# Window expansion in row-phase order with whole-run weights and four-line stores; sampled units loaded a pair earlier; own images kept by phase

**Trace summary.** One profiled execution on the slowest core, in us unless ns is written; L12 is line 12 of the kernel. 1 busy time (PEld: TensorE's weight loads), 2 busy tenths in 40 slices (PEclk: granted clock), 3 DMA queues, 4 the chain that ended last, 5 costly groups with the idle time before them and its releaser, 6 DMA issues. The chain is left out here.

```text
span 3404.5 us, 40665 instructions; the slowest of 8 cores (3368.0 to 3404.5 us)
## 1 busy us (share of the span) xinstructions
PE 2604.0 (76%) x15312; PEld 1196.8 (35%) x15312; DVE 1491.2 (44%) x2472; ACT 953.2 (28%) x1864; POOL 814.7 (24%) x839
## 2 busy tenths in 40 slices
PE   3799999969899945344444342999999989898979
PEld 2688888857644412111111110221222212121212
DVE  8265565546210010000001432666767766666652
ACT  6222221221223200000000121554545544444420
POOL 3111111110000000000000311554545545454532
PEclk9999999979999977666777766999999999999989
DMA  3011101135398878777889798565767666666631
GB/s 100 26 44 41 35 32 35 59 113 181 94 286 287 289 166 164 120 113 126 130 140 54 138 151 198 117 146 130 155 134 156 151 143 132 141 140 145 146 91 52
DMA packets 284282, 434.11 MB, mean 128 GB/s; under 512 B 112324, under 2 KB 195800, under 8 KB 263864
## 3 DMA queue, kind: packets, MB, share of 16 engines
q10 hardware_dynamic: 64768, 213.08, 31.3%
q1 hardware_dynamic: 212152, 196.17, 24.8%
q0 software_dynamic: 7168, 22.26, 2.0%
HBM read 371.45 MB, written 55.79 MB: 125 GB/s over the span
## 5 line engine op out<-in xcount | busy, mean ns | idle before, releaser
L1948 DVE SCALAR_TENSOR_TENSOR smp_picked<-ready_picks,ready_column,smp_line 128x512 f32<-128x512 bf16 x1024 | 706.5, 743 | 337.4 <-PE smp_line L1836 317.6
L1897 ACT ACTIVATE smp_away<-smp_t 128x512 int32<-128x512 f32 x1024 | 556.1, 595 | 540.9 <-PE smp_t L1797 485.9
L2016 POOL TENSOR_SCALAR smp_near<-smp_away 128x1024 f32<-128x1024 int32 (+1 forms) x544 | 546.5, 1008 | 465.9 <-ACT smp_away L1897 429.9
L1836 PE MATMUL smp_line<-smp_near,smp_columns 64*64 64x512 f32 x4096 | 574.9, 633 | 81.2 <-POOL smp_near L2016 64.2
L294 PE MATMUL att_proj<-feats_coarse,att_w_coarse 128*128 128x512 f32 x768 | 306.3, 399 | 19.0 <-POOL att_w_fine L480 19.0
L296 PE MATMUL att_proj<-feats_fine,att_w_coarse 128*128 128x512 f32 x768 | 300.4, 391 | 0.0
L295 PE MATMUL att_proj<-feats_coarse,att_w_fine 128*128 128x512 f32 x768 | 299.9, 391 | 0.0
L1063 PE MATMUL exp_acc<-window_w,window_mix 128*128 128x512 f32 x256 | 147.7, 743 | 194.1 <-DVE exp_mixed L1078 177.5
L1846 PE MATMUL smp_value_ps<-smp_picked,ready_fold 128*32 128x512 f32 x2048 | 277.9, 615 | 1.0 <-DVE smp_picked L1948 1.0
L1083 DVE TENSOR_TENSOR exp_y<-exp_mixed,window_pixels 128x512 f32<-128x512 f32 x32 | 35.4, 1107 | 550.3 <-DMA attended<-exp_y 550.1
L1063 PE MATMUL exp_acc<-exp_w,window_mix 128*128 128x512 f32 x256 | 136.8, 695 | 150.4 <-DVE exp_mixed L1078 129.2
(11 more groups left out here) (218 smaller groups left out, 2701.4 us busy)
## 6 DMA issues: line engine op xcount, KB each, us to landing
ready_picks<-planes ACTq DMA_DIRECT2D x248, 512.0 KB, 8.2
win_slots<-in_Wv_w_dram SPq DMA_DIRECT2D x64, 1024.0 KB
exp_w<-in_Wout_w_dram ACTq DMA_DIRECT2D x16, 2048.0 KB
window_w<-in_Wout_w_dram ACTq DMA_DIRECT2D x14, 2048.0 KB
planes<-off_out ACTq DMA_DIRECT2D x16, 640.0 KB, 10.6
attended<-exp_y SPq DMA_DIRECT2D x128, 66.0 KB, 18.0
off_x_in<-attended SPq DMA_DIRECT2D x8, 1056.0 KB
ln_x<-in_tokens_dram SPq DMA_DIRECT2D x16, 512.0 KB
```

The lines of the kernel that those rows point to most:

```text
L1836: last = pe.matmul(lines[i][half * SIDE:(half + 1) * SIDE, :], columns[slot][d, :], by[d, half, :], start=True, stop=True)
L1897: act.activation(to[:, half, :], t[:], ACT.Abs, scale=ONE).then_inc(away_done, 1)
L1948: dve.scalar_tensor_tensor(picked[(PAIR * tile + i) % (2 * GROUP)][:].rearrange("p (r x) -> p r x", r=PHASES), picks[m // LOADED][:, i, m ...
L2016: pool.tensor_scalar(to, by, -1.0 / ONE, 1.0, ALU.mult, ALU.add).then_inc(near_done, 1)
```

**Old kernel.**

| | us |
|---|---|
| median of 3 runs | 3415.37 (3407.78 to 3418.31) |
| profiled execution, device time | 3406.28 |
| its span, slowest core (core 1) | 3404.5 |
| spans of the 8 cores | 3368.0 to 3404.5 |

**Reference program.**

```python
# x: 32 images x 16 channels x 64 x 64; 4 windows of 32 x 32 per image, 8 heads
pfh = _heads(pf)                                    # patch features, per window
wfeat = _merge(einsum('...hnv,...hvd->...hnd', diag_scaled, pfh))
wf = _merge(wf) @ Wout_w                            # (128 windows x 1024) @ (1024 x 16384)
wfeat = wfeat + wf
out = wfeat.reshape(b, WN, WN, WS, WS, C).transpose(0, 5, 1, 3, 2, 4).reshape(b, C, SZ, SZ)
x = out + x                                         # "attended"
...
off = conv2d(x, W_ref) + b_ref                      # offsets: 4 fields per channel, mirrored, and the centre
coords = offs + base
samp = _grid_sample_zeros(x, coords[..., 0], coords[..., 1])
scr = samp.transpose(3, 4, 0, 1, 2).reshape(B, Hh, Ww, Cc, KE)
x = einsum('bhwck,ck->bhwc', scr, W_ws) + b_ws + x
x = conv2d(relu(conv2d(x, w1, b1)), w2, b2) + x     # twice, with weights of their own
```

**Change tried.**

- **Expansion.** The rows are done in the order of their phase (`rows_by_phase`), so that four rows in turn are four joined lines of `attended` of one phase. `Wout_w` is laid out on the host so that a row's slice is one run of 16 KB per partition. DVE writes `y` for four lines at a time with the two windows of a line side by side, in four adds of 32 partitions per row in place of one of 128; a store takes four whole padded lines (1,056 bytes) of 32 images, so there are 16 stores in place of 128. The patch features are loaded per row (2 KB pieces, ring of four) in place of four rows at once.
- **Sampling.** A unit is loaded in the pair before the one that weighs it; the first unit is weighed in pair 18, not 17, so 14 units are weighed there and 18 in `finish_images`.
- **Own images.** The core's sampled images get a DRAM buffer of their own, by phase, written as whole runs. The image that sampling reads is then in order of phase, and constants (`spread`, `centre_w`, a new `centre_x`) are permuted to fit; an image pair is loaded by four DMAs in place of one.

```diff
-            for row, t in enumerate(w_first):
-                sp.dma_start(t[:], w_out[:, row * ROW:(row + 1) * ROW].rearrange("(h p) n -> p h n", p=P)
-                             ).then_inc(w_first_loaded, 16)
+            for n, t in enumerate(w_first):
+                sp.dma_start(t[:].rearrange("p h n -> p (h n)"), w_out[n]).then_inc(w_first_loaded, 16)
...
+def rows_by_phase():
+
+    return [line - 1 for r in range(PHASES) for line in range(r or PHASES, WIN_SIDE + 1, PHASES)]
+
+
 def expand_windows(nc, xw, wf_t, kept, w_out, w_first, w_first_loaded, patches, attended):
     with ExitStack() as ctx:
@@ -1018,86 +1022,89 @@
         P = nc.NUM_PARTITIONS
         HEAD_ROWS = WIN_SIDE // HEADS
         FIRST = len(w_first)
+        ORDER = rows_by_phase()
+        ROWS = len(ORDER)
+        LINES = 4
+        TILES = ROWS // LINES
+        OWN_RING = 4
         w = [*w_first, *(sb(f"w{s}", [P, HEADS, ROW]) for s in range(2))]
         RING = len(w)
-        own = [sb(f"own{s}", [P, HEAD_ROWS * ROW]) for s in range(2)]
+        own = [sb(f"own{s}", [P, ROW]) for s in range(OWN_RING)]
         mixed = [sb(f"mixed{s}", [P, ROW]) for s in range(2)]
-        y = [sb(f"y{s}", [P, CH, WIN_SIDE + 2]) for s in range(2)]
+        y = [sb(f"y{s}", [WINS // 2 * BATCH, CH, LINES, PAD]) for s in range(2)]
         acc = [ctx.enter_context(nc.psum_tensor(f"exp_acc{s}", [P, ROW], F32)) for s in range(2)]
         w_loaded = [sem(f"w_loaded{s}") for s in range(RING)]
-        own_loaded = [sem(f"own_loaded{s}") for s in range(2)]
+        own_loaded = [sem(f"own_loaded{s}") for s in range(OWN_RING)]
         y_stored = [sem(f"y_stored{s}") for s in range(2)]
         acc_done, mixed_done, y_done, sides_zero = sem("acc_done"), sem("mixed_done"), sem("y_done"), sem("sides_zero")
-        ROWS = HEADS * HEAD_ROWS
-        STORED = 16 * WINS
+        STORED = 16 * 2
         windows = patches.rearrange("(b w x) d -> w b (x d)", b=BATCH, w=WINS)
         block = ctx.enter_context(nc.Block())
         @block.scalar
         def _(act):
-            for row in range(ROWS):
-                if row % HEAD_ROWS == 0:
-                    h = row // HEAD_ROWS
-
-                    since(act, mixed_done, (h - 1) * HEAD_ROWS)
-                    act.dma_start(own[h % 2][:], windows[:, :, row * ROW:(row + HEAD_ROWS) * ROW]).then_inc(own_loaded[h % 2], 16)
-                if row >= FIRST:
-
-                    since(act, acc_done, row + 1 - RING)
-                    act.dma_start(w[row % RING][:], w_out[:, row * ROW:(row + 1) * ROW].rearrange("(h p) n -> p h n", p=P)
-                                  ).then_inc(w_loaded[row % RING], 16)
+            def load_own(n):
+                row = ORDER[n]
+
+                since(act, mixed_done, n - OWN_RING + 1)
+                act.dma_start(own[n % OWN_RING][:], windows[:, :, row * ROW:(row + 1) * ROW]).then_inc(own_loaded[n % OWN_RING], 16)
+
+            for n in range(FIRST):
+                load_own(n)
+            for n in range(FIRST, ROWS):
+
+                since(act, acc_done, n - RING + 1)
+                act.dma_start(w[n % RING][:].rearrange("p h n -> p (h n)"), w_out[n]).then_inc(w_loaded[n % RING], 16)
+                load_own(n)
         @block.tensor
         def _(pe):
-            for row in range(ROWS):
-                s = row % 2
-                if row < FIRST:
+            for n in range(ROWS):
+                s, k = n % 2, n % RING
+                if n < FIRST:
                     pe.wait_ge(w_first_loaded, FIRST * 16)
                 else:
-                    k = row % RING
-                    pe.wait_ge(w_loaded[k], (row // RING + (k >= FIRST)) * 16)
-
-                since(pe, mixed_done, row - 1)
+                    pe.wait_ge(w_loaded[k], (n // RING + (k >= FIRST)) * 16)
+
+                since(pe, mixed_done, n - 1)
                 for h in range(HEADS):
-                    last = pe.matmul(acc[s][:], wf_t[:, h, :], w[row % RING][:, h, :], start=h == 0, stop=h == HEADS - 1)
+                    last = pe.matmul(acc[s][:], wf_t[:, h, :], w[k][:, h, :], start=h == 0, stop=h == HEADS - 1)
                 last.then_inc(acc_done, 1)
         @block.vector
         def _(dve):
             for s in range(2):
-                dve.memset(y[s][:, :, 0:WIN_SIDE + 2:WIN_SIDE + 1], 0.0).then_inc(sides_zero, 1)
-            for row in range(ROWS):
-                s, h = row % 2, row // HEAD_ROWS
-                if row % HEAD_ROWS == 0:
-                    dve.wait_ge(own_loaded[h % 2], (h // 2 + 1) * 16)
-                dve.wait_ge(acc_done, row + 1)
-
-                since(dve, y_done, row - 1)
-                at = row % HEAD_ROWS * ROW
-                dve.scalar_tensor_tensor(mixed[s][:], own[h % 2][:, at:at + ROW], kept[:, h:h + 1], acc[s][:],
-                                         ALU.mult, ALU.add).then_inc(mixed_done, 1)
-
-                since(dve, y_stored[s], row // 2 * STORED)
-                dve.wait_ge(mixed_done, row + 1)
-                dve.tensor_tensor(y[s][:, :, 1:1 + WIN_SIDE].rearrange("p h c -> p c h"),
-                                  mixed[s][:].rearrange("p (c h) -> p c h", h=CH),
-                                  xw[:, row * ROW:(row + 1) * ROW].rearrange("p (c h) -> p c h", h=CH), ALU.add
-                                  ).then_inc(y_done, 1)
+                dve.memset(y[s][:, :, :, 0:PAD:PAD - 1], 0.0).then_inc(sides_zero, 1)
+            for n, row in enumerate(ORDER):
+                s, h, t, line = n % 2, row // HEAD_ROWS, n // LINES, n % LINES
+                dve.wait_ge(own_loaded[n % OWN_RING], (n // OWN_RING + 1) * 16)
+                dve.wait_ge(acc_done, n + 1)
+                dve.scalar_tensor_tensor(mixed[s][:], own[n % OWN_RING][:], kept[:, h:h + 1], acc[s][:], ALU.mult, ALU.add
+                                         ).then_inc(mixed_done, 1)
+                if line == 0:
+
+                    since(dve, y_stored[t % 2], t // 2 * STORED)
+                dve.wait_ge(mixed_done, n + 1)
+                for v in range(WINS):
+                    of, to, col = slice(v * BATCH, (v + 1) * BATCH), v // 2 * BATCH, 1 + v % 2 * WIN_SIDE
+                    last = dve.tensor_tensor(y[t % 2][to:to + BATCH, :, line, col:col + WIN_SIDE].rearrange("p h c -> p c h"),
+                                             mixed[s][of].rearrange("p (c h) -> p c h", h=CH),
+                                             xw[of, row * ROW:(row + 1) * ROW].rearrange("p (c h) -> p c h", h=CH), ALU.add)
+                last.then_inc(y_done, 1)
         @block.sync
         def _(sp):
             sp.wait_ge(sides_zero, 2)
-            for row in range(ROWS):
-                s = row % 2
-                sp.wait_ge(y_done, row + 1)
-                for v in range(WINS):
-                    right = v % 2
-                    col, line = right * (WIN_SIDE + 1), row + 1 + v // 2 * WIN_SIDE
-                    sp.dma_start(attended[:, line % PHASES, :, line // PHASES, col:col + WIN_SIDE + 1],
-                                 y[s][v * BATCH:(v + 1) * BATCH, :, right:right + WIN_SIDE + 1]).then_inc(y_stored[s], 16)
+            for t in range(TILES):
+                first = ORDER[t * LINES] + 1
+                sp.wait_ge(y_done, (t + 1) * LINES)
+                for v in range(2):
+                    at = (first + v * WIN_SIDE) // PHASES
+                    sp.dma_start(attended[:, first % PHASES, :, at:at + LINES, :].rearrange("b c g w -> b c (g w)"),
+                                 y[t % 2][v * BATCH:(v + 1) * BATCH].rearrange("p c g w -> p c (g w)")).then_inc(y_stored[t % 2], 16)
             for s in range(2):
-                sp.wait_ge(y_stored[s], ROWS // 2 * STORED)
+                sp.wait_ge(y_stored[s], TILES // 2 * STORED)
...
                     for r in range(PHASES):
+                        sp.dma_start(own_images[:, r].rearrange("n g w -> n (g w)"), strip[r][0:OWN_IMAGES]
+                                     ).then_inc(own_stored, 16)
                         sp.dma_start(own[:, r:PHASE_ROWS * PHASES:PHASES, :],
-                                     strip[r][:].rearrange("p (g w) -> p g w", w=PAD)).then_inc(own_stored, 16)
+                                     strip[r][OWN_IMAGES:FULL].rearrange("p (g w) -> p g w", w=PAD)).then_inc(own_stored, 16)
...
     per_channel = BATCH // PAIR
-    return OWN_CH * per_channel - (per_channel + 1)
+    return OWN_CH * per_channel - (per_channel + 2)
...
-    def image_of(self, q, own):
-
-        return [(self.image[q % 2][:], own[q * PAIR:(q + 1) * PAIR, 1:1 + SIDE, 1:1 + SIDE])]
+    def image_of(self, q, own_images):
+
+        loads = []
+        for i in range(PAIR):
+            n, at = q * PAIR + i, i * SIDE
+            whole = (PHASES - 1) * (SIDE // PHASES)
+            loads.append((self.image[q % 2][at:at + whole, :], own_images[n, 1:PHASES, 0:SIDE // PHASES, 1:1 + SIDE]))
```

(71 more changed lines are left out.)

**After the run.** The edit saved 12.6% of the run time.

The changed kernel takes 2991.51 us (median of 4 runs, 2978.61 to 3137.82), the kernel before 3416.84 us (median of 4). The ratio is 0.8743 with a 95% interval of 0.87 to 0.8785: 425 us less. (The highest of the four runs had the cores of one die at a lower clock and is not compared, nor is a run of 3170.07 us in experiment 1, for the same reason.) The forecast was 3050 us with a range from 2995 to 3120 us, so the time lies 3.5 us under the range.

A forecast was written before the change was run, and what follows sets the result against it. The prediction took small pieces (132-byte stores, 2 KB weight pieces) to bound the expansion. It summed 3415 - 340 (expansion) - 30 (earlier unit load) + 3 (finish) to 3048 us and predicted 3050 us, 8 times in 10 between 2995 and 3120 us.

The forecast's parts named there:

- Step 1: Expansion: 132-byte stores and 2 KB weight pieces bound it; taking both away saves about 340 us of about 677 us.
- 300 us for the bytes: Expansion: 84 million bytes take 277 us at 288 GB/s, estimated as 300 us since features and stores go slower.
- 35 us for the end: End of the expansion: the last adds, stores and the next stage's first load take some 35 us.
- Step 2: Sampling: an earlier load of units saves 30 us of near 38 us; the unit moved to the finish costs about 3 us.
- Step 3: Sampling's own images: storing them by phase changes next to nothing; no time was given to it.
- The strongest way to the other side: Expansion stays at 130 GB/s (646 us), limited by bytes in flight; sampling gains nothing: about 3420 us; slower given 0.01.

The follow-up runs named there:

- experiment 1: The changed kernel with Wout_w laid out and loaded in 2 KB pieces as before, all else kept: 3013.76 us in the profiled one of two runs.

**Why the prediction was wrong, and where it was right.**

**The main cause of the 425 us: the small stores of the expansion.** In the kernel before, the expansion stored its rows with 128 DMAs in 65,536 pieces of 132 bytes. With only the weights laid out in 16 KB runs the kernel took 3395.6 us and the expansion 642 us (673 us before); with everything but that layout it took 3013.8 us and the expansion 353 us. So the stores of four joined lines, with the new order of rows that they need, bring 320 us of the stage, and the weights' layout brings 17 us behind them (31 us where it comes alone). The stores lacked throughput, not buffers: with eight buffers in place of two in the kernel before, the expansion still took 665 us, and at its end, where only stores were left, the 16 DMA engines were full and moved 27 GB/s. At that rate the 8.65 million bytes of the image take 8.65 MB / 27 GB/s = 0.32 ms, which is what joining the lines saved: the engines' time for the small stores came on top of their time for the weights. The Trainium skill, "DMA: Bandwidth & Descriptors", section "Specifications", asks for transfers of 512 bytes or more for full rate and says that smaller ones are done as read-modify-write; the 27 GB/s of this trace agree that such stores are slow, though no run shows the mechanism.

**Step 1, the expansion saves 340 us by small pieces taken away: right in size, half right in cause.** It saved 337 us (mean of the cores). The estimate was 300 us for the bytes and 35 us for the end; on the slowest core the last matmul began 308 us after the first and the next stage 30 us later, with the engines 0.86 busy at 273 GB/s. The prediction put stores and weight pieces side by side, but 2 KB weight pieces beside the joined stores still move at 251 GB/s. That they went slowly in the kernel before is thus put down to the stores, whose packets filled the same engines.

**Step 2, an earlier load of the units (the samples that GpSimd weighs) saves 30 us, the finish gives back 3 us: right in kind, but 20 us in place of 30.** With the units loaded in the pair that weighs them again, sampling took 20 us more and the finish 3 us less, and the kernel 3020.3 us against 2991.5 us. GpSimd's waits for samples (102 us before) are gone after. Two things were left out. Part of what made pairs with units slow was the image load, below. And the early load has a price of its own: PE now waits 29 us in pairs 17-31 for the coordinates that sampling loads (mean of the cores), where it waited 0.4 us in the kernel before and nothing with the late load put back.

**Step 3, own images by phase change next to nothing: wrong, and this is the step that put the time out of the range.** The prediction gave no reason for it. With the core's own images kept as before and the rest changed, the kernel took 3069.7 us against 2991.5 us, 78 us more. It has two parts:

- *51 us in sampling.* The kernel before loaded a pair of images with one DMA whose outermost dimension is the 2 images. Its 32 KB look like no load to speak of, and hardly anything waits for this load itself (1.7 us in the later pairs). But two other loads of every pair came late beside it: the picks, which DVE needs next, and the coordinates, which PE needs next. With the one load put back, DVE waited 12 times for picks, 19.3 us in 530 us (16 us in the first 16 pairs in the mean of the cores, against 0.4 us in the changed kernel), and pairs without units took 33.8 us in place of 32.6 us. The same waits stood in the trace of the kernel before, 16.8 us for picks and 13.2 us for coordinates in its pairs without units, and the prediction did not price them. Splitting the load alone, with all else of the buffer as before, brought sampling from 1136 to 1066 us (one DMA for each image) and 1063 us (four DMAs), and the wait for picks to 2 us or less (mean of the cores, first 16 pairs). The packets in flight set the loads apart: in a pair without units, at most 4 packets of 256 bytes (mean over these pairs) were in flight at once with the one load, against 11 to 12 when each image has a DMA of its own. The reading that fits is that the one load sat on few DMA engines and held up what the picks and coordinates had on those; the trace does not name the engine of a packet, so this is not shown. The place of the buffer has no part in it: with phases in one common buffer sampling took 1089 us, as in the changed kernel. Nor did the order of the lines make the one load slow, since the split loads keep the old order too. The Trainium skill, "DMA: Bandwidth & Descriptors", section "Why a DMA increments its semaphore by 16 and not by 1", says that the outermost dimension that is not 1 decides on how many engines a DMA runs, the largest number up to 16 that divides it on both sides: 2 for the 2 images. The trace agrees as far as it goes, with the 4 packets in flight. By the same rule, two of the changed kernel's four loads would run on 3 engines only, as their outermost dimension is 3 phases; the 6.5 packets in flight and the pairs with units at 35.6 us, against 34.1 to 34.3 us for loads of 48, 16 or 64 lines, agree with it, but these kernels differ in the order of the lines as well, and no run parts the two. So the change took only part of what is to be had: some 20 us of sampling are left, if line-wise loads can be had together with the new writes, which no run tried.
- *Some 20 us in the offset stage.* The strips of the core's own channels and images were written in 8,704 pieces of 264 bytes; the change writes half of them as 256 whole runs. The stage took 204.8 us after and 221.5 us before, and 223.9 to 227.2 us in the three kernels that kept the small pieces. PE's wait for its input in that stage is 122.6 us with the small pieces put back and 102.5 us in the changed kernel (slowest core of each). Of the work in this stage, these writes are what parts the kernels with the long stage from those with the short one, so they are the cause; that it is by the engines' time for pieces, as in the expansion, is an estimate: 320 us for 65,536 pieces are 4.9 ns for each, and at that price the 4,352 pieces that fall away are 21 us.

**The sum.** Expansion 337, offset stage 17, sampling 64, finish -3, and 4 us before the expansion make 419 us of the mean span (rounded); the prediction had 340, 0, 30, -3 and 0, in all 367. The 52 us between are 34 in sampling and 17 in the offset stage, both from the own images, and what is left cancels to 1. Measured alone, the units brought 20 of sampling's 64 us and not 30, so the own images brought some 44; the two misses of sampling partly hid each other. The time lies 58 us under the forecast but only 3.5 us under the range, which is less than the 17 us between the lowest of the four executions and the second highest. (Undone one at a time, the image load and the late units cost sampling 51 and 20 us, 71 in all against the 64 that came: they overlap a little.) The strongest way to the other side, that large pieces would still go at 130 GB/s with all eight cores reading, did not come about: in the expansion after all eight cores moved 260 to 279 GB/s.

**What stays open.** Pairs with units take 34 to 36 us and pairs without 32.6 us, even where nothing waits for the units' samples. PE then waits 34 us in all for coordinates in the changed kernel and 14 us with the images loaded line-wise (slowest core of each); what makes up the rest was not tried. Why the early load of a unit delays the coordinates was not tried either. The expansion began between 1221 and 1233 us (mean of the cores) in the ten kernels run, so the 4 us before it are put down to nothing. That the 132-byte stores are slow is measured; what in the engines or the memory makes them so is not.

**What to carry to other kernels.**

When the add before a store waits for stores of two rows ago, ask first for the bytes per piece: at 132 bytes the engines were full at 27 GB/s, and joining lines until a piece had about 1 KB was worth 320 us, while more buffers were worth nothing. Do not price a DMA by its bytes alone: a 32 KB load with an outermost dimension of 2 cost 70 us over 31 loads, and the loads that others waited for came late beside it; one DMA for each image, with the 64 lines outermost, took that away. Look in the waits for loads that are late by little and often. When a change rewrites a layout, price every transfer that it touches by its pieces and by its outermost dimension, the ones off the path too. And when a load is moved earlier, ask which other load it will now delay: here 102 us of GpSimd's waiting for samples, with 64 us of PE's waiting behind it, became 29 us of PE's waiting for coordinates.

**What the runs showed of the hardware that was not expected.**

- 132-byte stores from SBUF to DRAM kept the 16 DMA engines of a core full at 27 GB/s with no other transfers on that core to speak of (2.92 of 2.95 MB).
- The same 2 KB weight pieces went at 251 GB/s beside stores of 1,056 bytes, while the engines moved 130 GB/s in all beside stores of 132 bytes. Their packets took 190 ns in the mean beside the 132-byte stores and 118 ns beside the larger ones, so a packet's long time is no proof that its own size is to blame.
- One DMA in place of two for the same 128 lines of 256 bytes made each of sampling's pairs 1.2 us longer without units and 3.4 us longer with them (33.8 and 37.7 against 32.6 and 34.3 us).
